# One self-attention tile ahead of the cross-attention top-k, the rest beneath it, with turned value products

### Which function is being tuned?

```python
# per core: x and ctx of [512, 512], 16 heads of 32, all fp32
x = x + self_attention(layernorm(x))      # causal; q and k normalized per head with gamma, beta
x = x + cross_attention(layernorm(x), ctx):
    scores = Q @ K.T / sqrt(32)                       # [16, 512, 512]
    topk_scores, topk_indices = top_k(scores, 32)
    weights = softmax(topk_scores)
    context = sum over the 32 of weights * V[topk_indices]
    return context @ Wo.T + bo
x = x + ffn(layernorm(x)):                            # 512 -> 2048 -> 512, ternary weights, 8-bit rows
    return bitlinear(silu(bitlinear(x, w_gate)) * bitlinear(x, w_up), w_down)
return x
```

### What was edited?

The loop of steps is gone. Each engine has a list of units of its own (the tables `TENSOR`, `SCALAR`, `VECTOR`, `GPSIMD`), and runs a prologue, its list and a tail; semaphores alone tie the engines together. The prologue is tile 0's self attention, with a shape of its own, and the first cross scores. The self attention of tiles 1 to 3, the other projections, the quantizing of the MLP weights and the MLP of tiles 0 to 2 stand in the lists between the top-k's units; VectorE's list names before which of 128 rounds each further reduction stands. The tail ends the last slot and runs tile 3's MLP.

The value products are turned: 32 columns of values are stationary, 128 columns of turned probabilities move, and the four heads write 32 partitions each. There is no column of ones; ScalarE's exponentials sum the denominators, for cross attention from the 32 values found, and a logarithm in the bias normalizes ahead of the product. Cross scores are plain fp32 products of 32 rows for each head, and scores and turned probabilities are copied for two heads at once. The sums of absolute weights go from VectorE to ScalarE, the self-attention maxima are taken from PSUM for four heads at once, and the replaced value is -(2.0 ** 126), so that a multiplication with the searched copy takes the place of a second exponential and a subtraction. x1 and x2 stay in SBUF.

The core of the diff (in the tables `cs` is cross scores, `cp` turned cross probabilities, `co` cross values, `ss`, `sp`, `sv` the same of self attention, `smax` its maxima):

```diff
-LAG = 8
-FIRST, LAST = -6, 30
...
-                    def values(s, which, j):
-                        m = turned(s, which)
-                        label = (which, m, j)
-                        pe.wait_ge(turned_read, upto("turned_read", label))
-                        if j == 0:
-                            bank_free(s)
-                        pt = PT[C.parity("turned_full", label)]
-                        n, v = (m // NG + 1, sv) if which == "self" else (NT, cv)
-                        o = out_of(which, m)
-                        g = place(m)[0]
-                        for k in range(n):
-                            mm = pe.matmul(o[:, j * (HD + 1):(j + 1) * (HD + 1)], pt[:, k * P:(k + 1) * P],
-                                           v[:, k, HG * g + j, :], start=k == 0, stop=k == n - 1)
-                        if j == HG - 1:
-                            if which == "self":
-                                mm.then_inc(so_full, step("so_full", m))
-                            else:
-                                mm.then_inc(co_full, step("co_full", m))
-                    def self_scores(s, heads):
-                        n = scored(s, "self")
...
-                        pe.matmul(score_ps[C.parity("score_full", label)][:], cq_stack[:, g, j, :], ck_stack[:, g, j, :],
-                                  start=True, stop=True).then_inc(score_full, step("score_full", label))
...
-                    for s in slots:
-                        c = s - LAG
-                        top(c, 0, FIRST_MAX)
-                        top(c, 0, ROUND_1)
-                        sum_squares(s)
-                        norms(s)
-                        weight_scale(s)
-                        if on(c):
-                            mlp(s - 1, False)
-                        top(c, 0, ROUND_2)
-                        row_scale(s)
-                        if not on(c):
-                            mlp(s - 1, False)
-                        down(s - 1)
-                        top(c, 0, ROUND_3)
-                        top(c, 1, FIRST_MAX)
-                        head_norm(s)
-                        for half in range(2):
-                            self_maxima(s, half)
-                            self_bias(s, half)
-                        top(c, 1, ROUND_1)
-                        feed_stats_of(s + 1)
-                        if cross_tile(s) is None:
-                            cross_rows(s)
-                        top(c, 1, ROUND_2)
-                        self_rows(s)
-                        if cross_tile(s) is not None:
-                            cross_rows(s)
-                        mlp(s, True)
-                        weight_abs(s)
-                        top(c, 1, ROUND_3)
-                        if s == FIRST:
-                            centre()
-                @block.gpsimd
-                def _(pool):
...
+TENSOR = """
+cq.0 xT.1 ck.1 k.1 cs.1 q.1 v.1 cp.0.0 cv.0 kT.1 qT.1 cp.0.1 ck.2 ss.1.0 cv.1 sp.1.0.0 sp.1.0.1 xT.2 ck.3 sv.1.0 cs.2 k.2 ss.1.1
+q.2 sp.1.1.0 sp.1.1.1 v.2 sv.1.1 ss.1.2 cv.2 sp.1.2.0 sp.1.2.1 kT.2 qT.2 sv.1.2 ss.1.3 cv.3 sp.1.3.0 sp.1.3.1 co.0 sv.1.3 cp.1.0
+cp.1.1 out.1 cs.3 co.1 x1T.1 cp.2.0 cq.1 cp.2.1 xT.3 cs.4 co.2 k.3 cp.3.0 q.3 ss.2.0 v.3 sp.2.0.0 sp.2.0.1 wsum cp.3.1 cs.5 sv.2.0
+ss.2.1 co.3 sp.2.1.0 sp.2.1.1 cp.4.0 ss.2.2 sv.2.1 sp.2.2.0 sp.2.2.1 sv.2.2 cp.4.1 cs.6 xout.0 ss.2.3 co.4 kT.3 qT.3 sp.2.3.0
+sp.2.3.1 cp.5.0 sv.2.3 cp.5.1 cs.7 x2T.0 out.2 ss.3.0 co.5 x1T.2 cp.6.0 cp.6.1 sp.3.0.0 cq.2 sp.3.0.1 sv.3.0 cs.8 gate.0.0
+gate.0.1 gate.0.2 ss.3.1 gate.0.3 up.0.0 up.0.1 up.0.2 up.0.3 co.6 cp.7.0 sp.3.1.1 sp.3.1.0 cp.7.1 hT.0.0 hT.0.1 cs.9 sv.3.1
...
+VECTOR = """
+hs.8.1 smax.14.1.0 smax.18.1.1 hs.20.2 smax.22.1.2 smax.24.1.3 smax.34.2.0 ws.36 hs.39.3 smax.39.2.1 smax.42.2.2 smax.49.2.3
+x2a.50.0 smax.56.3.0 smax.65.3.1 ha.68.0 smax.72.3.2 smax.81.3.3 x2a.81.1 ha.93.1 x2a.104.2 ha.112.2
+"""
...
+            def self_values(t, g):
+                if t == 0:
+                    pe.wait_ge(*turned0[g])
+                    out = bank(("sv0", g))
+                    out = out[:, 0:2 * P].rearrange("p (k n) -> p k n", k=2)
+                else:
+                    for h in range(2):
+                        pe.wait_ge(*s_free[h][("sp", t, g)])
+                    pe.wait_ge(*so_copied[before(t, g) if (t, g) > (1, 0) else "cq0"])
+                    out = out_ps
+                if g == 0:
+                    pe.wait_ge(*copied(("v", t)))
+                for k in range(t + 1):
+                    turned = k if t else g % 2
+                    for j in range(HG):
+                        pe.matmul(out[j * HD:(j + 1) * HD, 0, :], sv[:, k, (HG * g + j) * HD:(HG * g + j + 1) * HD],
+                                  sPT[:, j, turned * P:(turned + 1) * P], start=k == 0, stop=k == t)
+                pe.wait_ge(*self_rr[(t, g)])
+                for j in range(HG):
+                    mm = pe.matmul(out[j * HD:(j + 1) * HD, 1, :], srr[:, g, j:j + 1].to_broadcast([P, HD]), ident[:],
+                                   start=True, stop=True)
+                mm.then_inc(*(so_full.step((t, g)) if t else x_full.step(("sv0", g))))
+            def cross_scores(n):
+                g, t = place(n)
+                pe.wait_ge(*copied(("ck", g)))
+                if n:
+                    pe.wait_ge(*copied(("cq", t)))
+                else:
+                    pe.wait_ge(*so_copied["cq0"])
...
+                for j in range(HG):
+                    head = slice(j * HD, (j + 1) * HD)
+                    mm = pe.matmul(score_ps[:, j, :], cqT[head, t % 2, g, :], ckT[head, g, :], start=True, stop=True)
+                    if j % 2:
+                        mm.then_inc(*s_full[j // 2].step(("cs", n)))
...
+            def cross_values(n, heads=range(HG)):
+                g = place(n)[0]
+                for k in range(NT):
+                    for j in heads:
+                        mm = pe.matmul(shared(("co", n))[j * HD:(j + 1) * HD, 0:P], cv[:, g, k, j * HD:(j + 1) * HD],
+                                       cPT[:, j, k * P:(k + 1) * P], start=k == 0, stop=k == NT - 1)
+                return mm
...
+            def round_of(n, h, r):
+                p = n % 2
+                def source(j):
+                    if r:
+                        return cW[:, j, :]
+                    return cS[:, p, j, :] if n or h else score_ps[:, j, :]
+                for j in (2 * h, 2 * h + 1):
+                    if r == 0:
+                        dve.wait_ge(*(s_free[h][("cs", n)] if n or h else s_full[h][("cs", n)]))
+                        if n >= 2:
+                            dve.wait_ge(*cross_den[(n - 2, j)])
+                            dve.wait_ge(*nmax_done[2 * (n - 2) + h])
+                    else:
+                        dve.wait_ge(*topk[(n, r - 1, "replace", j)])
+                    dve.max(top8[:, p, j, r, :], source(j)).then_inc(*topk.step((n, r, "max", j)))
+                for j in (2 * h, 2 * h + 1):
+                    if r == 0 and n:
+                        dve.wait_ge(*prob[(n - 1, j)])
+                    dve.wait_ge(*topk[(n, r, "max", j)])
+                    dve.match_replace(cW[:, j, :], top8[:, p, j, r, :], source(j), REPLACED).then_inc(*topk.step((n, r, "replace", j)))
+            def self_maxima(t, g):
+                n = (t + 1) * P
...
+                dve.tensor_reduce(snb[:, g, :], score_ps[:, :, 0:n], AXX, ALU.max, negate=True).then_inc(*smax.step((t, g)))
...
+            def denominators(m):
+                n, h = divmod(m, 2)
+                p = n % 2
+                act.wait_ge(*nmax_done[m])
+                for j in (2 * h, 2 * h + 1):
+                    act.wait_ge(*topk[(n, ROUNDS - 1, "max", j)])
+                    act.activation(spent[:, j, :], top8[:, p, j, :, :].rearrange("p a b -> p (a b)"), ACT.Exp, bias=nmax[:, p, j:j + 1],
+                                   accum_out=cden[:, p, j:j + 1]).then_inc(*cross_den.step((n, j)))
+                act.wait_ge(*cross_den[(n, 2 * h + 1)])
+                if n >= 2:
+                    act.wait_ge(*nbias_done[m - 4])
+                act.activation(clog[:, p, 2 * h:2 * h + 2], cden[:, p, 2 * h:2 * h + 2], ACT.Ln).then_inc(*cross_log.step(m))
+            def exponentials(m):
+                n, h = divmod(m, 2)
+                p = n % 2
+                act.wait_ge(*nbias_done[m])
+                for j in (2 * h, 2 * h + 1):
+                    if h == 0 or n < SLOTS - 1:
+                        act.wait_ge(*topk[(n, 0, "replace", j)])
+                    act.activation(cS[:, p, j, :], cS[:, p, j, :], ACT.Exp, bias=nbias[:, p, j:j + 1]).then_inc(*cross_exp.step((n, j)))
...
+                pool.tensor_tensor(cS[:, n % 2, j, :], cS[:, n % 2, j, :], cW[:, j, :], ALU.mult).then_inc(*prob.step((n, j)))
...
+            ahead = units(VECTOR)
+            for k in range(SLOTS * CELLS):
+                n, c = divmod(k, CELLS)
```

(193 more changed lines are left out.)

1884 lines of the change are left out of this document (914 added, 970 removed).

### What did one profiled run look like?

The page is one execution under the profiler, slowest core; times in us unless marked ns, Lnnn a source line. Parts: engine busy times, 40 slices in busy tenths (PEclk is TensorE's granted clock), DMA queues, the critical chain, the costliest instruction groups (busy, mean ns, idle before and its releaser), DMA issues.

```text
span 606.7 us, 7616 instructions; the slowest of 8 cores (595.9 to 606.7 us)
## 1 busy us (share of the span) xinstructions
PE 496.5 (82%) x2270; PEld 340.8 (56%) x2270; DVE 453.1 (75%) x1021; ACT 327.8 (54%) x629; POOL 229.8 (38%) x305
## 2 busy tenths in 40 slices
PE   0689989998978989999897899784777981777974
PEld 0235444475546777887656688543664751655632
DVE  4422655546799979998967698999799999986152
ACT  1035445255566668977672966753375653655151
POOL 2153113230144345435331712655263355449211
PEclk9999998898768585555886655888758575787698
DMA  7991667532420415214031310010020100010010
GB/s 203 328 302 40 178 200 240 167 123 55 162 71 0 157 35 168 86 77 157 1 96 61 78 46 1 1 35 0 10 72 8 52 2 18 1 53 1 17 35 18
DMA packets 23240, 50.88 MB, mean 84 GB/s; under 512 B 5024, under 2 KB 13216, under 8 KB 19360
## 3 DMA queue, kind: packets, MB, share of 16 engines
q1 hardware_dynamic: 23200, 50.39, 26.5%
HBM read 38.82 MB, written 3.15 MB: 69 GB/s over the span
## 4 chain that ended last, share of the span: by engine, by line
PE 53%; DVE 22%; ACT 12%; issue 6%; POOL 3%; SPq 2%; DMA 1%; DVEq 0%; POOLq 0%; ACTq 0%
PE bank L769 12%; PE bank L700 12%; DVE wa L1042 10%; DVE top L1037 8%; PE bank L685 6%; PE bank L719 4%; PE bank L806 4%; PE bank L833 4%; PE bank L741 3%; PE bank L824 2%; ACT PT L939 2%; ACT sP L954 2%; ACT wa L948 2%; DMA bias<-bsplit 1%; ACT mlp L1002 1%
## 5 line engine op out<-in xcount | busy, mean ns | idle before, releaser
L1042 DVE MATCH_REPLACE8 wa<-top,wa 128x512 f32<-128x512 f32 x256 | 171.1, 676 | 0.0
L1037 DVE MAX8 top<-wa 128x8 f32<-128x512 f32 x256 | 163.9, 680 | 8.6 <-ACT wa L948 8.6
L1415 POOL TENSOR_TENSOR wa<-wa 128x512 f32<-128x512 f32 x64 | 80.1, 1273 | 62.5 <-ACT wa L967 62.5
L700 PEld LDWEIGHTS bank<-cv,PT 128*128 128x128 f32 x512 | 86.4, 246 | 20.4 <-ACT PT L939 17.8
L700 PE MATMUL bank<-cv,PT 128*128 128x33 f32 x512 | 83.3, 317 | 14.1 <-ACT PT L939 14.0
L939 ACT ACTIVATE PT<-bank 128x512 f32<-128x512 f32 (+3 forms) x128 | 66.3, 525 | 52.7 <-PE bank L685 52.3
L700 PEld LDWEIGHTS bank<-sv,PT 128*128 128x128 f32 x320 | 59.3, 263 | 9.6 <-ACT PT L939 7.2
L700 PE MATMUL bank<-sv,PT 128*128 128x33 f32 x320 | 59.6, 329 | 5.3 <-ACT PT L939 5.2
L1189 DVE TENSOR_REDUCE smx<-sP 128x2 f32<-128x256 f32 (+3 forms) x32 | 26.0, 814 | 36.4 <-ACT sP L948 36.4
L685 PE MATMUL bank<-ident,wa 128*128 128x128 f32 x256 | 51.5, 339 | 0.0
L967 ACT ACTIVATE wa<-wa,cnb 128x512 f32<-128x512 f32 x64 | 43.4, 739 | 12.9 <-DVE wa L1042 12.9
(11 more groups left out here) (134 smaller groups left out, 764.3 us busy)
## 6 DMA issues: line engine op xcount, KB each, us to landing
stage<-in_mlp SPq DMA_DIRECT2D x24, 1024.0 KB, 6.1
ck_stack<-part SPq DMA_DIRECT2D x64, 64.0 KB, 2.0
wa<-in_wa SPq DMA_DIRECT2D x4, 768.0 KB, 10.5
cq_stack<-part SPq DMA_DIRECT2D x64, 48.0 KB, 2.0
late<-x_rows SPq DMA_DIRECT2D x8, 256.0 KB, 2.7
late<-in_x SPq DMA_DIRECT2D x4, 256.0 KB, 13.7
mlp<-in_ctx_t SPq DMA_DIRECT2D x1, 1024.0 KB, 10.0
mlp<-in_wck SPq DMA_DIRECT2D x1, 1024.0 KB, 12.2
```

What stands on the lines that cost most here:

```text
L700: mm = pe.matmul(o[:, j * (HD + 1):(j + 1) * (HD + 1)], pt[:, k * P:(k + 1) * P], v[:, k, HG * g + j, :], start=k == 0, stop=k == n - 1)
L1037: dve.max(top8[:, j, r, :], src).then_inc(topk, step("topk", (c, r, "max", j)))
L1042: dve.match_replace(cW[j], top8[:, j, r, :], src, REPLACED).then_inc(topk, step("topk", (c, r, "replace", j)))
L1415: pool.tensor_tensor(cS[m % 2][j], cS[m % 2][j], cW[j], ALU.subtract).then_inc(cprob, step("cprob", (m, j)))
```

### What were the times without the change?

| what | before |
|---|---|
| median of the timed runs | 608.57 us |
| span of the profiled execution, slowest core (core 1) | 606.7 us |
| span of the eight cores | 595.9 to 606.7 us |
| PE busy | 496.5 us (82%) |
| PEld busy | 340.8 us (56%) |
| DVE busy | 453.1 us (75%) |
| ACT busy | 327.8 us (54%) |
| POOL busy | 229.8 us (38%) |
| bytes moved by DMA | 50.88 MB |

### Faster or slower?

Faster: a run takes 20.4% less time than it did.

The kernel takes 487.75 us (median of 4 runs, 482.59 to 495.15) against 608.12 us. The ratio is 0.7956, with a 95% interval from 0.7939 to 0.7973, or about 484 us; it leaves out two disturbed executions that the median holds. The forecast was 498 us, 472 to 532.

The account below looks back on a forecast made before the run. VectorE's search was taken to bound the middle, with TensorE's work fitting beneath it. 57 us ahead of the search, 405 us of middle and 37 us of tail summed to 499 us; predicted 498 us, range 472 to 532.

Parts of the forecast that it names:

- The start of the search: Ahead of the first MAX8: weight load (some 10 us), centring, two projections, tile 0's attention, first cross scores; estimated 57 us.
- The search stretch: The middle, bounded by VectorE: search 355 us, other VectorE work and 12 us of waits, 405 us in all.
- The other VectorE work: In the middle, beneath the search: twelve self maxima, about 21 us, and some 17 us of head sums and MLP maxima.
- The waits: In the middle: 12 us of waits added to VectorE's work to reach 405 us.
- The tail: Behind the search: a serial chain of small steps, 37 us instead of 54, with probabilities normalized ahead and residual inside the product.
- TensorE's room: Beneath the search: some 350 us of TensorE's work fit under VectorE's 393 us, with little slack at the low granted clock.
- The turned products: On TensorE: cross value products, 83.3 us busy before, fall to well under half; as much expected for self attention.
- The low clock that the range was widened for: TensorE's low granted clock, 0.57 around 240 us before, leaves little slack, hence a range wider upward, to 532 us.
- The strongest case for a slower kernel: Turned products save nothing; TensorE's 427 us outside head and tail take 560 us at clock 0.57; kernel 655 us; slower 0.03.

### Why was the prediction right?

**The main cause.** The search, which VectorE must do in any order, starts at 58.6 us instead of 141.7 us, and TensorE was relieved enough to feed it from then on. Of the 123.4 us by which the profiled span fell (606.7 to 483.3 us), 83.1 are the earlier start, 26.5 a shorter search stretch (from the first MAX8 to the end of the last search; 12.2 us less work of VectorE, 14.3 us less idle time), 13.8 a shorter tail behind it. Neither part of the change does it alone:

| profiled span, us | old order | new order |
|---|---|---|
| old value products | 606.7 | 560.6 |
| turned, one head after another | 589.8 | 488.4 |
| turned, the four heads in turn | not run | 483.3 |

The two steps alone give 16.9 and 46.1 us, 63.0 together; both at once give 118.3 with the heads one after another, and 123.4 with the heads in turn. In the two kernels that cross the parts (589.8 and 560.6 us) the attention output stands transposed, while the number of instructions stays the same. "New order" holds the other changes of the rewrite too (plain fp32 cross scores, copies for two heads at once, one full-width exponential less), whose shares were not measured one by one.

Together they are not small. With tile 1's self attention and most cross keys and values put ahead of the search again, the kernel after has its search start at 136.4 us, close to the old 141.7, and spans 542.4 us. The 123.4 us so fall into three steps: 16.9 for turning the products in the old order (606.7 to 589.8), 47.4 for the rest of the rewrite with the search still late (589.8 to 542.4), 59.1 for the early start (542.4 to 483.3). As each part's worth depends on what is there already, another order of the steps would split the sum otherwise.

**The start of the search**, forecast at 57 us, came at 58.6 us. The steps that the 57 us were added up from were not put down, so the agreement can't be traced further. Putting tile 1's self attention and most cross keys and values ahead of it moved it to 136.4 us and the kernel from about 484 to 541.97 us, with all work the same.

**The search stretch**, forecast at 405 us (355 of search, 38 of other VectorE work, 12 of waits), took 385.2 us. The mis-sized term is the search: 355 us was the sum of the busy times of MAX8 (163.9), MATCH_REPLACE8 (171.1) and its value load (20.1), whose records overlap by about 0.09 us where they meet. A round for two heads takes 2.51 us in the timeline, and 128 rounds 321 us. The other VectorE work was 357.9 - 321.3 = 36.6 us, as forecast. The waits were 27.3 us instead of 12: 22.3 us of them are two waits for copies of cross scores, 6.2 us at about 101 us and 16.1 us at about 132 us, while tile 1's self attention goes through TensorE and ScalarE. Two errors of opposite sign, -34 and +15 us, left 20 us. That they partly cancel is luck, not a hit of the forecast.

**The tail**, forecast at 37 us, took 39.5 us, against 53.3 us before. The forecast gave as its reasons probabilities that are normalized ahead and a residual inside the product; their shares were not measured. What the traces show is another part of it: in the kernel before, the last transposes and the down product of tile 2's MLP stood in the tail's chain for 6.4 us (574.40 to 580.81 us), and in the kernel after they are done beneath the search.

**TensorE's room.** About 350 us of work beneath the search were forecast; it was 294.5 us. The turned products were forecast at well under half; the cross ones fell from 83.3 to 23.0 us busy. The low clock that the range was widened for did not come: the granted clock was 0.88 in the search stretch, 0.70 before.

**The strongest case for a slower kernel** was that the turned products save nothing, TensorE falls to a clock of 0.57 and the kernel takes 655 us. Its mechanism is real: with the old products in the new order VectorE idles 88.4 us in the search stretch instead of 27.3, and the fastest run takes 561.4 us. Its size was off by about 94 us. The clock of 0.57 was read from 60 us of the trace and put on the whole stretch; that run shows 0.81. Even so the kernel stayed faster than before.

### What carries over to other kernels?

Find the engine whose own work fills the longest stretch, and ask what must be done before its first instruction; all else can go beneath it, as long as the engine that feeds it keeps room. Price both parts together: here the new order without the cheaper products gave 46 us, the cheaper products without the new order 17 us, and both 123 us. Size the bounding stretch by the distance between starts in a timeline, not by a sum of busy times of groups, which was 34 us too high here.

### What did the runs show of the hardware?

- In the new order, a product of a 128x128 fp32 tile with 32 columns of values costs TensorE 0.300 us busy with the 128 columns stationary, 0.179 us with the 32 columns stationary and the four heads one after another, and 0.090 us with the four heads in turn, each writing 32 partitions of its own. The granted clocks of these search stretches were 0.81, 0.91 and 0.88, so a part of the first step may be the clock's: scaled by it, 0.300 us would be 0.27 us, an estimate. The Trainium skill, page "TensorE: Matmul & The Clock Gate", section "Why this matters for your kernels", says that products with few output rows run at once if each output stands in its own 32 partitions, and gives 2.38 times for three of them. The trace agrees in kind: here four of them gave 0.179 / 0.090 = 2.0 times, in fp32 with 128 moving columns.
- In the old order the same turning, one head after another, brought only 0.325 to 0.280 us for each product. There four products of a head stand between other work of TensorE, where the new order has all sixteen of four heads together. That this is the reason was not tested.
- The granted clock followed neither the busy share of TensorE nor the kind of product alone. In the search stretch it was 0.70 before (busy 341.5 of 411.7 us, 83%) and 0.86 with only the value products turned (299.2 of 398.5 us, 75%); in the new order it was 0.81 with the old products (384.8 of 446.7 us, 86%), 0.91 with turned products one head after another (314.3 of 389.2 us, 81%), 0.88 with the heads in turn (294.5 of 385.2 us, 76%), and 0.80 on six of eight cores with tile 1 ahead (on one of them 245.9 of 367.4 us, 67%). The levels are 1.2 and 2.4 GHz, so 0.70 means that part of the stretch ran at the lower one. Turning the products raised the clock in both orders (0.70 to 0.86, 0.81 to 0.91), but the same old products ran at 0.70 in one order and at 0.81 in the other. What decides it was not tested.
